# A fused attention and ternary feed-forward block on one core: other instruction orders, no negated means, four norm slots, weighing tiles moved

### What does this kernel compute?

```python
def attention(x, W, b):                        # x: 8 groups x 512 tokens x 128
    q, k, v = split(einsum('bsd,fd->bsf', x, W) + b, 3)
    attn = einsum('bik,bjk->bij', q, k) / 128
    attn = softmax(attn, axis=1)               # over the queries i
    return einsum('bij,bjk->bik', attn, v)

def ternary_linear(x, w):                      # w rounded to -1, 0, 1
    alpha = mean(abs(w))
    w_t = sign(w) * (abs(w) > 0.5 * alpha)
    x_norm = x / (rms(x) + 1e-8)
    return einsum('bsd,fd->bsf', x_norm, w_t)

x = x + attention(layernorm(x), W, b)
x = x + ternary_linear(gelu(ternary_linear(layernorm(x), w_up)), w_down)   # 128 -> 512 -> 128
```

### What does the change do?

In steps 1 to 6 ScalarE's and VectorE's work is ordered anew, and in steps 10 to 14 ScalarE's (TensorE's and GpSimd's order in steps 1 to 6 is written out but is the same). The negated mean is no longer computed: the norm subtracts the mean instead of adding its negative. Statistics, roots and reciprocals get four slots in place of two. Behind the first half, VectorE's statistics for groups 4 to 7 are placed elsewhere, and `weigh_whole` of the last group is split 3 + 1 in place of 2 + 2, with the one tile ahead of the first `sum_squares`.

```diff
-        bn = sb("bn", [P, 2, TILES, 6])
+        bn = sb("bn", [P, 4, TILES, 6])
...
-                nc.gpsimd.tensor_scalar(nmean[:, u, :], mv[:, u, 0, :], -1.0, 0.0, ALU.mult, ALU.add)
...
-                                                   nmean[:, u, t:t + 1], rstd[:, u, t:t + 1], ALU.add, ALU.mult)
+                                                   mv[:, u, 0, t:t + 1], rstd[:, u, t:t + 1], ALU.subtract, ALU.mult)
...
             # ScalarE
             for s in range(A_END):
+                if 0 < s < A_END - 1:
+                    kq_head(s + 1)
+                    exp(s, 0)
+                    exp(s, 1)
+                    p_head(s, 0)
+                    exp(s, 2)
+                    exp(s, 3)
+                    x_head(s + 2)
+                    p_head(s, 1)
+                    v_head(s)
+                    p_head(s, 2)
+                    continue
...
             for s in range(A_END, B_END):
+                if A_END + 1 < s < B_END - 1:
+                    x_head(s + 1)
+                    gelu(s, 0)
+                    gelu(s, 1)
+                    gelu(s, 2)
+                    h_head(s, 0)
+                    gelu(s, 3)
+                    h_head(s, 1)
+                    h_head(s, 2)
+                    h_head(s, 3)
+                    continue
...
             # VectorE
             for s in range(A_END):
+                if 0 < s < A_END - 1:
+                    if s >= 2:
+                        add_attention(s - 2)
+                    divide_values(s - 1)
+                    x_rest(s + 1)
+                    maximum(s, 0)
+                    maximum(s, 1)
+                    if s >= 2:
+                        v_rest(s - 1)
+                    exp_bias(s, 0)
+                    if s == A_END - 2:
+                        norm_reciprocal(s + 2)
+                    maximum(s, 2)
+                    maximum(s, 3)
+                    if s > 3:
+                        combine_stats(s + 3)
+                    exp_bias(s, 1)
+                    kq_rest(s + 1)
+                    if s == A_END - 3:
+                        apply_norm(s + 2)
+                    else:
+                        token_stats(s + 4 if s > 3 else s + 3)
+                    if s == 3 or s == A_END - 3:
+                        token_stats(s + 4)
+                    if s <= 3:
+                        combine_stats(s + 3)
+                    continue
...
             ternary(1)
+            token_stats(A_END + 4)
             h_rest(A_END, 0)
             h_rest(A_END, 1)
             h_rest(A_END, 2)
             h_rest(A_END, 3)
-            token_stats(A_END + 4)
-            for s in range(A_END + 1, B_END - 1):
-                if s > A_END + 1:
-                    x_rest(s + 1)
+            token_stats(A_END + 5)
+            norm_reciprocal(A_END + 3)
+            combine_stats(A_END + 4)
+            h_rest(A_END + 1, 0)
+            x_rest(A_END + 2)
+            token_stats(A_END + 6)
+            mean_square(A_END)
+            h_rest(A_END + 1, 1)
+            h_rest(A_END + 1, 2)
+            combine_stats(A_END + 5)
+            h_rest(A_END + 1, 3)
+            add_attention(A_END - 1)
+            rms_reciprocal(A_END)
+            add_ffn(A_END)
+            for s in range(A_END + 2, B_END - 1):
+                x_rest(s + 1)
                 if s + 2 < B_END:
                     norm_reciprocal(s + 2)
                 h_rest(s, 0)
                 mean_square(s - 1)
                 h_rest(s, 1)
+                if s == A_END + 2:
+                    combine_stats(A_END + 6)
+                if s == A_END + 4:
+                    combine_stats(A_END + 7)
                 h_rest(s, 2)
-                if s == A_END + 1:
-                    x_rest(s + 1)
-                if s + 3 < B_END:
-                    combine_stats(s + 3)
                 h_rest(s, 3)
-                if s + 4 < B_END:
-                    token_stats(s + 4)
-                if s == A_END + 1:
-                    add_attention(A_END - 1)
                 rms_reciprocal(s - 1)
+                if s == A_END + 3:
+                    token_stats(A_END + 7)
                 add_ffn(s - 1)
...
             # TensorE
             project_up(A_END)
-            weigh_whole(A_END - 1, range(0, 2))
+            weigh_whole(A_END - 1, range(0, 3))
             for s in range(A_END + 1, B_END):
                 if s > A_END + 1 and s + 1 < B_END:
                     transposes(s + 1)
                 project_up(s)
                 if s == A_END + 1:
                     transposes(s + 1)
+                    weigh_whole(A_END - 1, range(3, TILES))
                 sum_squares(s - 1)
...
                 project_down(s - 1)
-                if s == A_END + 1:
-                    weigh_whole(A_END - 1, range(2, TILES))
```

More of the change, by code:

```diff
@@ L101, in build @@
         tern_half = sb("tern_half", [P, F], F16)
-        bn = sb("bn", [P, 2, TILES, 6])
[L105 to L109, removed]
+        bn = sb("bn", [P, 4, TILES, 6])
+        mv = sb("mv", [P, 4, 3, TILES])
+        root = sb("root", [P, 4, 2, TILES])
+        den = sb("den", [P, 4, TILES])
+        rstd = sb("rstd", [P, 4, TILES])
         p_half = sb("p_half", [P, 2, TILES])
@@ L404, in roots @@
             def roots(n):
-                u = n % 2
+                u = n % 4
                 pool.wait_ge(stats_ready, n + 1)
-                nc.gpsimd.tensor_scalar(nmean[:, u, :], mv[:, u, 0, :], -1.0, 0.0, ALU.mult, ALU.add)
                 nc.gpsimd.tensor_scalar(mv[:, u, 2, :], mv[:, u, 1, :], LN_EPS, S_N**-2 if n < A_END else RMS_EPS**2,
@@ L426, in apply_norm @@
                 for t in pool_tiles(n):
-                    last = nc.gpsimd.tensor_scalar(xn[:, u, t * D:(t + 1) * D], x[:, n % GROUPS, t * D:(t + 1) * D],
-                                                   nmean[:, u, t:t + 1], rstd[:, u, t:t + 1], ALU.add, ALU.mult)
+                    last = nc.gpsimd.tensor_scalar(xn[:, n % 2, t * D:(t + 1) * D], x[:, n % GROUPS, t * D:(t + 1) * D],
+                                                   mv[:, u, 0, t:t + 1], rstd[:, u, t:t + 1], ALU.subtract, ALU.mult)
                 last.then_inc(xn_pool, 1)
@@ L463, in _ @@
             for s in range(A_END):
+                if 0 < s < A_END - 1:
+                    if s >= 2:
+                        p_rest(s - 1, 0)
+                    if s >= 2:
+                        p_rest(s - 1, 1)
+                    if s >= 2:
+                        p_rest(s - 1, 2)
+                    if s + 2 < A_END:
+                        roots(s + 2)
+                    if pool_tiles(s + 2):
+                        apply_norm(s + 2)
+                    if s + 3 >= A_END:
+                        roots(s + 3)
+                    continue
                 if s >= 1:
@@ L495, in token_stats @@
                 for t in range(TILES):
-                    last = nc.vector.bn_stats(bn[:, n % 2, t, :], x[:, n % GROUPS, t * D:(t + 1) * D])
+                    last = nc.vector.bn_stats(bn[:, n % 4, t, :], x[:, n % GROUPS, t * D:(t + 1) * D])
                 last.then_inc(bn_done, 1)
             def combine_stats(n):
[L500 to L504, removed]
+                u = n % 4
+                if n >= 4:
+                    if n - 4 < A_END:
+                        dve.wait_ge(rstd_done, n - 3)
                     else:
-                        dve.wait_ge(root_ready, n - 1 - A_END)
+                        dve.wait_ge(root_ready, n - 3 - A_END)
                 dve.wait_ge(bn_done, n + 1)
@@ L520, in apply_norm @@
                 for t in dve_tiles(n):
-                    last = nc.vector.tensor_scalar(xn[:, u, t * D:(t + 1) * D], x[:, n % GROUPS, t * D:(t + 1) * D],
-                                                   nmean[:, u, t:t + 1], rstd[:, u, t:t + 1], ALU.add, ALU.mult)
+                    last = nc.vector.tensor_scalar(xn[:, n % 2, t * D:(t + 1) * D], x[:, n % GROUPS, t * D:(t + 1) * D],
+                                                   mv[:, u, 0, t:t + 1], rstd[:, u, t:t + 1], ALU.subtract, ALU.mult)
                 last.then_inc(xn_dve, 1)
@@ L956, in _ @@
             for s in range(A_END):
+                if 0 < s < A_END - 1:
+                    scores(s)
+                    project_keys(s + 1)
+                    project_values(s)
+                    if s == 1:
+                        weigh_whole(0, range(TILES))
+                    else:
+                        weigh_values(s - 1)
+                    transposes(s + 2)
+                    continue
                 scores(s)
```

### What did one profiled run look like?

One profiled execution on the slowest core, in us unless ns is written; L12 is line 12 of the kernel. 1 busy time (PEld: TensorE's weight loads), 2 busy tenths in 40 slices (PEclk: granted clock), 3 DMA queues, 4 the chain that ended last, 5 costly groups with the idle time before them and its releaser, 6 DMA issues.

```text
span 128.9 us, 3395 instructions
## 1 busy us (share of the span) xinstructions
PE 117.1 (91%) x1209; PEld 87.3 (68%) x1209; DVE 115.2 (89%) x416; ACT 87.4 (68%) x187; POOL 88.3 (69%) x149
## 2 busy tenths in 40 slices
PE   4896988999999999999997977999998989999990
PEld 1252545959678595875956762997886868697980
DVE  2899889899799998999989969699999999988993
ACT  3092393968959598694984899909694949596500
POOL 2349888098797988888899668563969697603340
PEclk9999999999999999999999999999999999999998
DMA  3992000000000000000000000001111102020204
GB/s 107 305 373 90 3 0 5 0 0 0 5 3 3 0 5 0 0 3 0 5 0 0 0 0 5 0 0 39 50 39 48 46 35 84 5 81 5 84 0 163
DMA packets 3040, 5.12 MB, mean 40 GB/s; under 512 B 464, under 2 KB 848, under 8 KB 3024
## 3 DMA queue, kind: packets, MB, share of 16 engines
q1 hardware_dynamic: 2880, 4.92, 10.6%
q10 hardware_dynamic: 144, 0.00, 0.1%
HBM read 2.82 MB, written 2.10 MB: 38 GB/s over the span
## 4 chain that ended last, share of the span: by engine, by line
DVE 42%; ACT 19%; PE 13%; issue 11%; POOL 10%; DMA 2%; DVEq 0%; POOLq 0%
ACT prob L336 10%; DVE psQ L551 8%; DVE xT_lo L527 5%; DVE bn L496 5%; DVE h_lo L593 4%; ACT p_hi L342 4%; DVE x L620 4%; POOL xn L427 3%; POOL rms L448 3%; PE psO L865 3%; DMA x<-in_x 2%; DVE v_lo L571 2%; DVE mv L509 2%; DVE on_diag L604 2%; DVE v_s L564 2%
## 5 line engine op out<-in xcount | busy, mean ns | idle before, releaser
L427 POOL TENSOR_SCALAR xn<-x,nmean,rstd 128x128 f32<-128x128 f32 x56 | 25.5, 468 | 8.6 <-DVE rstd L586 6.8
L336 ACT ACTIVATE prob<-psS,nbias,scl 128x512 f32<-128x512 f32 x32 | 24.5, 776 | 5.0 <-DVE nbias L556 4.9
L433 POOL TENSOR_TENSOR p_lo<-prob,p_hi 128x512 f16<-128x512 f32 x18 | 20.3, 1159 | 5.3 <-ACT p_hi L342 5.3
L593 DVE SCALAR_TENSOR_TENSOR h_lo<-h_hi,psS 128x512 f16<-128x512 f16 x32 | 20.7, 679 | 1.9 <-ACT h_hi L358 1.8
L551 DVE TENSOR_REDUCE psQ<-psS 128x1 f32<-128x512 f32 x32 | 20.7, 690 | 0.7 <-PE psS L835 0.7
L351 ACT ACTIVATE psS<-psS 128x512 f32<-128x512 f32 x32 | 17.7, 597 | 1.2 <-PE psS L880 1.2
L358 ACT ACTIVATE h_hi<-psS 128x512 f16<-128x512 f32 x32 | 17.7, 623 | 0.0
L496 DVE BATCH_NORM_STATS2 bn<-x 128x6 f32<-128x128 f32 x64 | 13.7, 278 | 1.9 <-DMA x<-in_x 1.9
L849 PE MATMUL psO<-v_hi,p_hi 128*128 128x128 f16 x72 | 13.3, 220 | 0.9 <-DVE v_lo L571 0.8
L879 PE MATMUL psS<-xT_hi,tern 128*128 128x512 f16 x32 | 12.2, 380 | 1.6 <-DVE h_lo L593 1.6
L415 POOL TENSOR_TENSOR root<-mv,p_half 128x8 f32<-128x8 f32 x8 | 13.1, 1638 | 0.7
(11 more groups left out here) (148 smaller groups left out, 339.1 us busy)
## 6 DMA issues: line engine op xcount, KB each, us to landing
x<-in_x SPq DMA_DIRECT2D x8, 256.0 KB, 5.1
out<-x SPq DMA_DIRECT2D x7, 256.0 KB, 2.0
ffn_w<-in_w_up_t SPq DMA_DIRECT2D x1, 256.0 KB, 4.4
ffn_w<-in_w_down_t SPq DMA_DIRECT2D x1, 256.0 KB, 4.6
out<-x SPq DMA_DIRECT2D x2, 128.0 KB, 1.7
w_nat<-in_w SPq DMA_DIRECT2D x1, 192.0 KB, 2.9
b_col<-in_b_cols ACTq DMA_DIRECT2D x1, 1.5 KB, 3.0
```

The source lines that it names most:

```text
L336: nc.scalar.activation(prob[:, s % 2, j, :], psS[j][:, :], ACT.Exp, bias=nbias[:, j:j + 1], scale=scl[:, EXP_SCALE:EXP_SCALE + 1], accum_o ...
L427: last = nc.gpsimd.tensor_scalar(xn[:, u, t * D:(t + 1) * D], x[:, n % GROUPS, t * D:(t + 1) * D], nmean[:, u, t:t + 1], rstd[:, u, t:t + ...
L433: nc.gpsimd.tensor_tensor(p_lo[:, s % 2, j, :], prob[:, s % 2, j, :], p_hi[:, s % 2, j, :], ALU.subtract).then_inc(plo_pool, 1)
L593: nc.vector.scalar_tensor_tensor(out=h_lo[:, s % 2, c, :], in0=h_hi[:, s % 2, c, :], scalar=-1.0 / S_H, in1=psS[c][:, :], op0=ALU.mult, op ...
```

### How fast was the old version?

| what | before |
|---|---|
| median of 3 runs | 130.66 us (130.59 to 130.69) |
| profiled execution, its own time | 130.68 us |
| profiled execution, its span | 128.9 us |
| TensorE (PE) busy | 117.1 us, 91% |
| VectorE (DVE) busy | 115.2 us, 89% |
| ScalarE (ACT) busy | 87.4 us, 68% |
| GpSimd (POOL) busy | 88.3 us, 69% |
| chain that ended last, by engine | DVE 42%, ACT 19%, PE 13%, issue 11%, POOL 10%, DMA 2% |
| mean granted TensorE clock | 0.996 |

### What was expected?

TensorE and VectorE were taken as nearly full in the first half (7.75 and 7.57 of 7.80 us), with room where the halves meet; 0.9 + 1.6 = 2.5 us off, shaded to 128.4 us, range 127.3 to 129.8.

### What happened to the run time?

Slower: a run takes 9.1% more time than it did.

The changed kernel takes 142.24 us (141.88 to 143.54, 4 runs) where the kernel before takes 130.63: 1.0906 times as long, 95% interval 1.0837 to 1.0974.

What follows compares the result with a forecast made beforehand.

Steps and rivals of the forecast that it cites:

- The dropped negation: On GpSimd, which was taken as not full: the negated mean no longer computed, counted as nothing.
- First half, 0.9 us off: Steps 1 to 7: earlier x_head removes VectorE's occasional 0.44 us wait for xT_hi; 0.9 us, about half at step 7.
- Where the halves meet, 1.6 us off: Between the halves: third weighing tile and statistics fill VectorE's idle time, about 1.6 us of its two waits' 2.1 us.
- The way to the other side: Cast between exponentials delays the last two in six steps, costing 2.1 us, ending at 131.2 us; slower by over 0.2%: 0.08.

### Why was the prediction wrong?

The main cause of the 11.6 us is one operation: GpSimd's norm of a 128x128 float32 tile, (x + a) * b with one a and one b per partition, takes 452 ns, and (x - a) * b takes 792 ns. With that operation alone exchanged in the kernel before, and tiles, counts and orders kept, the kernel took 142.42 us; with it alone put back in the changed kernel, 130.89 us.

- *"The dropped negation lies on GpSimd, which is not full, and I count nothing for it."* This is the step that failed. It looked at the instruction that goes (0.2 to 0.4 us a group) and not at the one whose operation changes, and so took subtract to cost what add does. On VectorE that held (348 ns a tile with add, 345 with subtract); on GpSimd it was 340 ns more on each of 56 tiles, 19.0 us. Nor was GpSimd's slack large: 6.76 of 7.80 us busy in a step of the first half. Four tiles a step add 1.36 us and fill that, so GpSimd set the step: 9.09 us in the first half, part of it the closed loop told below, and 6.8 to 7.5 us in four of the second half, where steps had taken 5.6 to 6.4 us. 69% busy over the whole span hid this.
- *First half, 0.9 us off: x_head, ScalarE's cast of the transposed norm to its high part xT_hi, comes two casts earlier and spares VectorE its wait for it.* This step failed too. The wait went, but the time did not. With add in place, the new order of steps 1 to 6 alone took 132.19 us, 1.5 us more than before. The second and third cast of the probabilities now stand behind x_head, x_head behind the transposes, and so GpSimd's remainders of the probabilities came late and ran into VectorE's v_lo, the remainder of the values, which took 1.0 to 1.4 us in place of 0.55. With those two casts put back ahead of x_head, and add in place, the kernel took 129.22 us, though VectorE's waits for xT_hi are back in full there (1.2 us in three places, as before): that wait was not what the step hung on. Even so the end of the first half (the seventh attention sum) came at 72.59 us, before at 72.66: the 0.9 us is nowhere. TensorE and VectorE had been busy 7.75 and 7.57 us of a 7.80 us step.
- *Where the halves meet, 1.6 us off.* Right in mechanism and somewhat large: with add in place the kernel took 132.19 us without and 130.89 us with the new order behind step 7, 1.3 us. The third weighing tile went into TensorE's wait, and the first squares no longer kept VectorE waiting. About 0.5 us of it shows by the first rms reciprocal; the rest comes in the steps behind, where the statistics had stood (two steps of 5.62 and 5.67 us in place of 6.40 us, against one of 6.26 us in place of 5.62 us). ScalarE's new order in steps 10 to 14 is in this difference too; its share was not measured by itself. In the changed kernel this was not visible as a gain in the end time, because GpSimd set the pace behind it.
- *The way to the other side: the cast between the exponentials costs about 2.1 us.* It named the right place on ScalarE and the wrong mechanism. With add in place, that cast kept and only the other two put back, the kernel took 129.22 us, and 129.28 us with ScalarE's whole old order: the cast between costs nothing. The price, 1.7 us of 130.89 us, came from the two casts behind x_head. With the slow subtraction they cost more, as GpSimd then waits for them in a closed loop: the norm on GpSimd feeds the transposes, these feed x_head, x_head holds up the second cast, and GpSimd stands idle 0.80 us for it. With ScalarE's old order in steps 1 to 6, the changed kernel took 138.92 us, 3.3 us less.

The parts do not add up singly. The subtraction costs 11.8 us in the kernel before and 11.35 us in the changed kernel (142.24 against 130.89 us with add). That the two totals, 142.42 and 142.24 us, are nearly the same is chance: with subtract in place, ScalarE's new order in steps 1 to 6 costs 3.3 us, and all other parts of the change together bring 3.5 us (142.42 against 138.92 us). Which of them bring it was not tried; GpSimd, which sets the pace there, is busy 3.3 us less (108.2 against 104.9 us), as the 16 instructions for the mean are gone, so once GpSimd is full the dropped negation may be worth something after all. What makes subtract slow inside GpSimd is not shown here, and other pairs of operations were not tried.

### What carries over to other kernels?

A changed operation can be a changed price, as subtract in place of add was on GpSimd here: find a row of the same operation on the same engine, or time it, before an instruction is saved by rewriting its neighbour. Judge an engine's slack by the step that it works in and by what the change adds there, not by its share of the span. When an order is interleaved anew, follow each moved instruction to the engine that waits for it, and ask which instructions now run at the same moment.

### What did the runs show of the hardware that was not expected?

- GpSimd's two-operation tensor_scalar on 128x128 float32 with two per-partition scalars: 452 ns (median) as add and multiply, 792 ns as subtract and multiply, whether the scalar lay in a tile of its own or in the statistics' tile. VectorE: 348 and 345 ns (means).
- VectorE's tensor_tensor with two inputs in SBUF (128x384, 0.55 us) ends 0.40 to 0.42 us after a GpSimd tensor_tensor (128x512, two inputs in SBUF) that it meets, and takes up to 1.43 us in all; without the meeting it takes 0.55 us.
